# Decoder kernel on eight cores: TensorE order and throwaway matmuls in L0x; block-scaled weights rounded by TensorE sums instead of VectorE and GpSimd

### What does this kernel compute?

```python
x = x + _L0_xattn_ref(_layernorm(x), ctx, ...)
x = x + _L0_ffn_ref(_layernorm(x), ...)
...
x = x + _L1_ffn_ref(_layernorm(x), w_gate, w_up, w_down)

def _quantize_elem(x, ebits, mfrac, max_norm):
    ax = jnp.abs(x)
    priv = jnp.floor(jnp.log2(jnp.where(ax == 0, 1.0, ax)))
    priv = jnp.maximum(priv, float(-2 ** (ebits - 1) + 2))
    scale = jnp.exp2(priv - mfrac)
    return jnp.clip(jnp.round(x / scale) * scale, -max_norm, max_norm)

def _quantize_mx(x, ebits, mfrac, emax_elem, max_norm):   # blocks of 32 on the last axis
    amax = jnp.max(jnp.abs(xb), axis=-1, keepdims=True)
    sexp = jnp.floor(jnp.log2(jnp.where(amax == 0, 1.0, amax))) - emax_elem
    scale = jnp.exp2(jnp.clip(sexp, -127.0, 127.0))
    return (_quantize_elem(xb / scale, ebits, mfrac, max_norm) * scale).reshape(x.shape)

def _q_act(x): return _quantize_mx(x, 2, 3.0, 2.0, 7.5)
def _q_w(w):   return _quantize_mx(w, 2, 1.0, 2.0, 6.0)
gate, up = (jnp.einsum('bsh,oh->bso', _q_act(x), _q_w(w)) for w in (w_gate, w_up))
out = jnp.einsum('bsh,oh->bso', _q_act(jax.nn.silu(gate) * up), _q_w(w_down))
```

### What does the change do?

The rounding moves to TensorE: it sums, in PSUM, a constant c per element (bf16), the weight (fp32), and minus c. ScalarE makes the sizes |w| in bf16 from which VectorE takes block maxima and c by 16-bit passes; ScalarE also copies the rounded values back as bf16, and VectorE clips these. The host lays each run of blocks so that the 32 elements of a block are apart and the blocks are adjacent. Pieces are handled in pairs (six rounds), buffers and banks change with that, and GpSimd keeps only the norms' powers and its later work. In L0x TensorE's order of matmuls is altered and 16 throwaway matmuls are added to the 6 that stand between its scores and the 4 ahead of them; in L0F, L1 and L1x there are fewer throwaway matmuls.

```diff
-        FILL = {"L0x": 4, "L0F": 8, "L1": 7, "L1x": 5, "L2": 7, "L2x": 1, "L2F": 1, "L3": 7, "L3q": 4, "L3x": 7, "L3F": 8}
+        FILL = {"L0x": 4, "L0F": 2, "L1": 0, "L1x": 3, "L2": 7, "L2x": 1, "L2F": 1, "L3": 7, "L3q": 4, "L3x": 7, "L3F": 8}
         FILL_MAXIMA = {"L0x": 6}
         FILL_EXP = 2
-        FILL_DOWN = {"L1": 7, "L1x": 4, "L2": 0, "L3": 7}
+        FILL_DOWN = {"L1": 0, "L1x": 1, "L2": 0, "L3": 7}
...
                 most(0, range(4))
                 w.wait_ge(*at("identR"))
-                warm(psum[2], FILL_MAXIMA["L0x"])
+                warm(psum[2], 6)
+                most(1, (0, 1))
+                warm(psum[2], 4)
+                most(1, (2,))
+                warm(psum[2], 3)
                 carry(0)
-                most(1, (0, 1))
-                most(1, (2,))
                 turn_max(0)
+                w.wait_ge(*at("l0xq", 3))
+                warm(psum[7], 2)
                 most(1, (3,))
                 less_high(0)
                 most(2, (0,))
+                warm(psum[7], 2)
                 scores(0, range(4))
+                warm(psum[2], 2)
+                most(2, (1,))
+                warm(psum[2], 1)
                 carry(1)
-                most(2, (1,))
                 turn_max(1)
                 most(2, (2,))
                 less_high(1)
                 most(2, (3,))
+                warm(psum[3], 2)
                 scores(1, (0, 1))
...
-                mx_weight(4)
+                mx_turn(1)
                 seed("L1", (4, 1, 2, 3, 0))
                 scores("L1", kT)
                 softmax_values("L1")
+                mx_round(3)
+                mx_turn(2)
                 down("L1", "l1o", [("oT", "L1", c) for c in range(2)], oT, l1o)
...
+                mx_turn(3)
                 seed("L1x")
                 scores("L1x", kTx)
                 softmax_values("L1x")
+                mx_round(5)
                 q8_weight(1)
-                for i in range(7, 9):
-                    mx_weight(i)
+                mx_turn(4)
...
+                    if half == 0:
+                        mx_turn(0)
+                mx_round(1)
                 bk = residual("L0F", 3)
...
-            def mx_weight(i):
-                n, k = MXW[i]
-                bk = take(mx_bank(i), "mxT", n, k)
-                w.wait_ge(*at("mxo", "w", n, k))
-                bb = bk[:, 0:256].bitcast(BF)
-                for q in range(4):
-                    to = q % 2 * 256 + q // 2 * 128 if n < 2 else q * 128
-                    i_ = e.transpose(bb[:, to:to + 128], mxq[i % 2][:, q * 128:q * 128 + 128], identb[:, :])
-                i_.then_inc(*inc("mxTz", n, k))
+            def mx_round(j):
+                n, k0 = j // 2, 2 * (j % 2)
+                for k in (k0, k0 + 1):
+                    bk = take(MXP[j][k - k0], "mxv", j)
+                    c = mxw[n % 2][:, 512 * k:512 * k + 512]
+                    w.wait_ge(*at("mxc", n))
+                    w.wait_ge(*at("nidentb"))
+                    mm(bk[:, :], identb[:, :], c, start=True)
+                    mm(bk[:, :], ident[:, :], mxraw[:, 2048 * n + 512 * k:2048 * n + 512 * k + 512])
+                    mm(bk[:, :], nidentb[:, :], c, stop=True).then_inc(*inc("mxP", j))
+            def mx_turn(j):
+                n, k0 = j // 2, 2 * (j % 2)
+                bb = take(MXZ[j], "mxT", j)[:, :].bitcast(BF)
+                w.wait_ge(*at("mxk", j))
+                for k in (k0, k0 + 1):
+                    for q in range(4):
+                        to = q % 2 * 512 + (2 * (k - k0) + q // 2) * 128 if n < 2 else (4 * (k - k0) + q) * 128
+                        i = e.transpose(bb[:, to:to + 128], mxw[n % 2][:, 512 * k + q * 128:512 * k + q * 128 + 128], identb[:, :])
+                i.then_inc(*inc("mxTz", j))
...
-                for i in range(9, 12):
-                    mx_weight(i)
+                mx_turn(5)
...
-            for i in range(2):
-                mx_weight(i)
+            mx_round(0)
             l0f()
+            mx_round(2)
             l1()
-            for i in range(5, 7):
-                mx_weight(i)
             q8_weight(0)
+            mx_round(4)
             l1x()
...
+                e.activation(nidentb[:, :], ident[:, :], ACT.Copy, scale=-1.0).then_inc(*inc("nidentb"))
...
+                mx_sizes(0)
                 high(0)
...
-            def mx_weight(i):
-                n, k = MXW[i]
-                bb = psum[mx_bank(i)][:, 0:256].bitcast(BF)
-                w.wait_ge(*at("mxTz", n, k))
+            def mx_sizes(n):
+                w.wait_ge(*at("load", "mxraw", n))
+                if n == 2:
+                    w.wait_ge(*at("mxTz", 1))
+                for half in range(2):
+                    o_ = 1024 * half
+                    e.activation(mxw[n % 2][:, o_:o_ + 1024], mxraw[:, 2048 * n + o_:2048 * n + o_ + 1024], ACT.Abs,
+                                 scale=2.0 ** 22 * (1 - 2.0 ** -9)).then_inc(*inc("mxA", n))
+            def mx_rounded(j):
+                n, k0 = j // 2, 2 * (j % 2)
+                w.wait_ge(*at("mxP", j))
+                for k in (k0, k0 + 1):
+                    e.copy(mxw[n % 2][:, 512 * k:512 * k + 512], psum[MXP[j][k - k0]][:, :]).then_inc(*inc("mxv", j))
+            def mx_turned(j):
+                n, k = j // 2, j % 2
+                bb = psum[MXZ[j]][:, :].bitcast(BF)
+                w.wait_ge(*at("mxTz", j))
                 if n < 2:
-                    i_ = e.copy((mgT, muT)[n][:, :, k * 256:k * 256 + 256], cut(bb, 2))
+                    i_ = e.copy((mgT, muT)[n][:, :, k * 512:k * 512 + 512], cut(bb, 2))
                 else:
-                    i_ = e.copy(mdT[:, 4 * (k % 2):4 * (k % 2) + 4, k // 2 * 128:k // 2 * 128 + 128], cut(bb, 4))
-                i_.then_inc(*inc("mxT", n, k))
+                    i_ = e.copy(mdT[:, :, k * 128:k * 128 + 128], cut(bb, 8))
...
             ready(ACT.Silu)
-            for i in range(2):
-                mx_weight(i)
+            mx_sizes(1)
+            mx_rounded(0)
             hT_copy("L0F")
-            for half in range(2):
-                silu(E[:, half * 512:half * 512 + 512], 4 + 2 * half, 512, ("gate0", half, 0), ("silu0", half))
-            for i in range(2, 4):
-                mx_weight(i)
+            silu(E[:, 0:512], 4, 512, ("gate0", 0, 0), ("silu0", 0))
+            mx_turned(0)
+            silu(E[:, 512:1024], 6, 512, ("gate0", 1, 0), ("silu0", 1))
+            mx_rounded(1)
             ready(ACT.Exp)
+            mx_rounded(2)
             hT_copy("L1")
             x_copy("L0F")
             q_copy("L1", 1)
             v_copy("L1", 3)
-            mx_weight(4)
+            mx_turned(1)
+            mx_sizes(2)
             attend("L1")
-            for i in range(5, 7):
-                mx_weight(i)
+            mx_rounded(3)
+            mx_turned(2)
             q8_weight(0)
+            mx_rounded(4)
             hT_copy("L1x")
             x_copy("L1")
             q_copy("L1x", 1)
+            mx_turned(3)
             attend("L1x")
             ready(ACT.Silu)
+            mx_rounded(5)
             q8_weight(1)
-            for i in range(7, 9):
-                mx_weight(i)
+            mx_turned(4)
             oT_copy("L1x")
             x_copy("L1x")
             w.wait_ge(*at("hqTz"))
             for half in range(2):
                 silu(E[:, half * 512:half * 512 + 512], 1 + 2 * half, 512, ("mxg", half, 0), ("mxsilu", half))
             ready(ACT.Exp)
-            for i in range(9, 12):
-                mx_weight(i)
+            mx_turned(5)
...
             def mx_blocks(n):
-                kc, least, top = 1.5 * 2.0 ** 22, 2.0 ** -100, 6.0
-                a, hi, lo = (mxbs[n % 2][:, j, :] for j in range(3))
-                w.wait_ge(*at("load", "mxraw", n))
-                if n > 1:
-                    w.wait_ge(*at("mxu", "w", n - 2, 3, 3))
-                for k in range(4):
-                    src = mxraw[:, 2048 * n + 512 * k:2048 * n + 512 * k + 512]
-                    e.tensor_reduce(a[:, 16 * k:16 * k + 16], src.rearrange("p (n k) -> p n k", k=32), AX, ALU.max,
-                                    apply_absolute_value=True).then_inc(*inc("mxb", n, 0))
+                nb = 8 if n < 2 else 16
+                groups = 64 // nb
+                run, least = 16 * nb, 2.0 ** -78
+                most = cut(gq[:, :], groups)
+                sizes = cut(mxw[n % 2][:, :], groups)
+                a, c0, hi, lo = (mxb[n % 2][:, j, :] for j in range(4))
+                w.wait_ge(*at("mxA", n))
+                e.tensor_tensor(most[:, :, 0:run], sizes[:, :, 0:run], sizes[:, :, run:2 * run], ALU.max).then_inc(*inc("mxm", n, 0))
+                for level in range(1, 5):
+                    run //= 2
+                    w.wait_ge(*at("mxm", n, level - 1))
+                    e.tensor_tensor(most[:, :, 0:run], most[:, :, 0:run], most[:, :, run:2 * run], ALU.max
```

(139 more changed lines are left out.)

### What does the profiler show before the change?

How to read it: one execution, slowest core, us unless ns; L and a number is a source line. 1 busy time by engine, 2 the same in 40 slices (tenths; PEclk the granted TensorE clock), 3 DMA queues, 4 the chain that set the end, 5 groups by cost and what they waited for, 6 DMA issues and landing times.

```text
span 242.4 us, 4477 instructions; the slowest of 8 cores (239.8 to 242.4 us)
## 1 busy us (share of the span) xinstructions
PE 214.3 (88%) x1905; PEld 166.5 (69%) x1906; DVE 147.3 (61%) x294; ACT 70.2 (29%) x158; POOL 56.5 (23%) x59
## 2 busy tenths in 40 slices
PE   7987999998989798888248899988999999998985
PEld 4864654476958785784113589977999986784784
DVE  2377727966859965887999344543192646494511
ACT  2253542615322032263151203144211301161020
POOL 4010000456557300640471510000023500000000
PEclk9999755899999799999875999999999999999999
DMA  5999999569947000049200000070000000000000
GB/s 99 283 303 349 339 338 270 190 175 300 325 149 260 3 4 3 0 110 296 96 1 0 3 0 3 3 260 0 3 0 3 0 0 0 3 3 0 0 3 23
DMA packets 7402, 25.43 MB, mean 105 GB/s; under 512 B 1571, under 2 KB 4803, under 8 KB 5973
## 3 DMA queue, kind: packets, MB, share of 16 engines
q1 hardware_dynamic: 7382, 25.15, 33.2%
HBM read 24.99 MB, written 0.16 MB: 104 GB/s over the span
## 4 chain that ended last, share of the span: by engine, by line
PE 59%; DVE 16%; issue 12%; POOL 6%; ACT 3%; DMA 2%; SPq 0%; POOLq 0%; DVEq 0%
PE bank L270 58%; POOL mxw L1584 3%; POOL mxq L1586 2%; DMA w<-in_w 2%; DVE h L1148 2%; DVE mxw L1337 1%; POOL rstd L1579 1%; DVE ng L1196 1%; DVE mxw L1342 1%; DVE x L1316 1%; DVE mxb L1316 1%; ACT hT L908 1%; DVE mxw L1339 1%; DVE stats L1141 1%; PE bank L291 1%
## 5 line engine op out<-in xcount | busy, mean ns | idle before, releaser
L1584 POOL TENSOR_TENSOR mxw<-mxw 128x512 f32<-128x512 f32 x12 | 21.0, 1746 | 47.2 <-DVE mxw L1342 47.2
L1579 POOL TENSOR_TENSOR rstd<-mv,mhalf 128x1 f32<-128x1 f32 x12 | 6.6, 550 | 103.2 <-DVE mv L1144 103.2
L270 PE MATMUL bank<-identb 128*128 128x512 bf16 x103 | 27.2, 402 | 0.0
L270 PE MATMUL bank<-hT,w 128*128 128x128 f32 x172 | 22.4, 292 | 2.5 <-ACT hT L908 1.8
L270 PEld LDWEIGHTS bank<-hT,w 128*128 128x128 f32 x172 | 21.3, 205 | 3.9 <-issue 2.3
L270 PE MATMUL bank<-ident,ng 128*128 128x128 f32 (+1 forms) x192 | 20.4, 320 | 2.6 <-DVE ng L1228 1.5
L270 PEld LDWEIGHTS bank<-ident,ng 128*128 128x128 f32 (+1 forms) x192 | 17.7, 172 | 4.5 <-DVE ng L1228 1.7
L270 PEld LDWEIGHTS bank<-identb 128*128 128x128 bf16 x103 | 10.1, 104 | 11.1 <-issue 2.6
L908 ACT COPY hT<-bank 128x128 f32<-128x128 f32 x22 | 4.8, 270 | 40.2 <-PE bank L291 40.2
L1586 POOL TENSOR_TENSOR mxq<-mxw 128x512 bf16<-128x512 f32 x12 | 15.9, 1324 | 0.9
L979 ACT ACTIVATE E<-bank 128x512 f32<-128x512 f32 x16 | 9.6, 597 | 20.2 <-PE bank L270 20.2
(11 more groups left out here) (261 smaller groups left out, 424.4 us busy)
## 6 DMA issues: line engine op xcount, KB each, us to landing
w2f<-in_w2f SPq DMA_DIRECT2D x1, 4104.0 KB, 19.2
mxraw<-in_mx SPq DMA_DIRECT2D x3, 1024.0 KB, 18.7
w0f<-in_w0f SPq DMA_DIRECT2D x3, 1024.0 KB, 13.9
w<-in_t SPq DMA_DIRECT2D x3, 768.0 KB, 7.4
w<-in_w SPq DMA_DIRECT2D x1, 2048.0 KB, 29.3
w0f<-in_w2f SPq DMA_DIRECT2D x1, 2048.0 KB, 9.0
mxraw<-kernels SPq DMA_DIRECT2D x1, 2048.0 KB, 11.7
w<-in_w SPq DMA_DIRECT2D x4, 256.0 KB, 5.0
```

The lines of the kernel that those rows point to most:

```text
L270: return e.matmul(out, lhsT, rhs, start=start, stop=stop, skip_group_check=True)
L1579: e.tensor_tensor(rstd[:, :], mv[:, 1:2], mhalf[:, :], ALU.pow).then_inc(*inc("rstd", L))
L1584: e.tensor_tensor(u, u, c, ALU.add).then_inc(*inc("mxp", *key))
```

### What were the times without the change?

| | us |
|---|---|
| median of 3 runs (lowest to highest) | 245.49 (245.31 to 245.93) |
| profiled execution, its own time | 244.21 |
| its span on the slowest core (eight cores: 239.8 to 242.4) | 242.4 |
| busy: TensorE, VectorE, ScalarE, GpSimd | 214.3, 147.3, 70.2, 56.5 |
| granted TensorE clock, mean over the span, core 2 | 0.936 |
| a ScalarE pass over 128x512 (silu, exponential) | 0.60 |
| 7 throwaway matmuls, bf16, 512 columns, at 70 us | 1.68 |
| 16 fp32 matmuls of 256 columns (down projection of L0F) | 3.62 |

### What happened to the run time?

New time over old: 1.075, so slower.

| | us |
|---|---|
| before, median of 4 executions (lowest to highest) | 245.42 (245.31 to 245.93) |
| changed, median of 4 executions (lowest to highest) | 263.63 (262.24 to 264.63) |
| ratio, 95% interval | 1.075 (1.069 to 1.081) |
| profiled execution, its own time; its span on the slowest core | 264.63; 262.8 |

The account below looks back on a forecast made before the run. In L0x half-clock TensorE was on the chain, with VectorE's maxima and ScalarE's exponentials the next limit. Terms: -4 + 4.4 - 0.8 - 1.5 + 2.5 - 5.5 = -4.9 us, giving 240.6 us, range 235.0 to 246.3.

Parts of the forecast that it names:

- L0x, minus 4 us at 2.4 GHz: L0x: throwaway matmuls fill TensorE's early idle time, lifting the half clock; 4 us back, not 8.
- L0F, plus 4.4 us on ScalarE and TensorE: L0F: ScalarE's sizes and copies ahead of hT, plus 2.5 net; TensorE's round of sums before the down projection, 1.9.
- minus 0.8 because GpSimd no longer holds up the norm of L1: Norm of L1: GpSimd's rounding, 1.26 us, no longer holds it up; minus 0.8 us.
- L1 and L1x, plus 1.0 in all (minus 1.5, plus 2.5): L1's maxima no longer wait behind weight maxima, minus 1.5; in L1 and L1x ScalarE's extra copies delay oT, plus 2.5.
- L1F, minus 5.5 us: L1F: without VectorE's weight steps ahead of the gate and steps slowed while GpSimd works, minus 5.5 us.
- The rival that was named: L0x: clock falls anyway, 16 added matmuls cost 4 us; with L0F's 4.4 us, 248.5 us; slower given 0.14.

Follow-up runs that it names:

- the L0x part alone: Kernel before with only L0x's new matmul order, banks and 16 added throwaway matmuls, old weight rounding: 259.55 us, against 263.23 us for the kernel before.

### Why was the prediction wrong?

**The main cause of the measured 18 us: the granted clock of some cores went to 0.81, and the change did not have to be there for it.** In the profiled execution of the changed kernel four cores ran at 0.81 from 146 us to the end and took 261.7 to 262.8 us; the other four took 242.6 to 246.7. The measured comparison set four executions of the changed kernel, all with such cores, beside four of the kernel before, none of which can have had them, by their times of 245.31 to 245.93 us. Timed again on three more occasions, the unaltered kernel before took 263.23, 263.19 and 263.9 us, with cores at 0.81 in 7 of 7, 7 of 11 and 10 of 11 executions, and a trace of it shows one pair of cores at 0.81 from 59 to 219 us. This is the step of the prediction that failed first: its sum had no term for cores that run at 0.81, since the rows it was made from show only 1.00, 0.50 and mixtures of the two. Page "TensorE: Matmul & The Clock Gate" of the Trainium skill (Part 1, "Seeing it yourself") tells of a peak-current limiter that takes the clock to 13/16, 0.8125, once three cores of a die run dense matmuls. The level agrees with the traces here. The scope doesn't: the page has the whole die, and here it was pairs of cores, 0 and 1 at 0.84 mean clock while 2 and 3 had 0.936 and 0.922. Nor does the length: the page has it last as long as the load, and in three traces it ended after 160 us, in one of them with TensorE still busy for 17.61 of the next 19 us. Where they differ, the measurement decides.

**Did the change make it likelier?** This stays open. Counting every execution, 16 of 18 of the changed kernel and 27 of 36 of the kernel before were touched, which is to say had a core at 0.81; where both ran unaltered in the same rounds it was 12 of 14 and 17 of 22. With the L0x part alone 40 of 48 cores were touched, without the throwaway matmuls 12 of 48, and 24 of 56 of the kernel before beside them. That would fit a clock that answers to load, but on the next two chips the changed kernel had 38 of 112 cores at it (34%) and the kernel before in the same rounds 48 of 176 (27%), too near to call. Why the first comparison fell 4 to 0 is not known.

**Like with like, the change costs about 3 us, where 4.9 us of gain were forecast.** On the same chip, executions without 0.81 took 247.8 and 248.4 us against 243.6 to 246.4, and free cores 244.55 against 241.4 us. Where both are touched it is 269.3 against 263.9 us. So steps of the sum failed besides. Taken one by one, by the medians of each stage over eight cores free of 0.81:

- L0x, minus 4 us at 2.4 GHz: right in cause, and near in size. The granted clock at 36 to 39 us rose from 0.50 to 1.00, and the stage shrank from 36.9 to 32.4 us. The size owes something to luck: the forecast halved 8 us because the clock might fall again, which it didn't, and half of the gain belongs to the other part of the change. With the new L0x and the old rounding the stage took 34.6 us, because VectorE's weight steps stood ahead of the output.
- L0F, plus 4.4 us on ScalarE and TensorE, and minus 0.8 because GpSimd no longer holds up the norm of L1, which falls in the same stage: plus 3.6 forecast, plus 4.8 measured, 1.2 too small. The wait of that norm did go (0.74 us before, 0.07 after). ScalarE's 1.89 us of sizes and 0.96 us of copies stood ahead of hT in place of 0.96 us of turned copies, plus 1.9 where 2.5 had been forecast; a round of sums took 2.6 us, where 1.9 had been estimated; and turning the weights took 0.45 us of TensorE, for which there was no term. The rest isn't accounted for. On three of eight cores it was plus 6.4: after TensorE's wait for ScalarE, 2.03 us long instead of 0.97, their clock fell (0.57 at 56 to 60 us). The forecast had no term for that either.
- L1 and L1x, plus 1.0 in all (minus 1.5, plus 2.5): measured minus 0.5 for L1 and plus 2.7 for L1x, 1.2 too small. A round of sums and its two copies (1.07 us) came onto the path, and in L1x a turned copy of 0.93 us stood ahead of the scores and another 1.07 us of rounded copies ahead of the copy of the 8-bit weights. The minus 0.5 flatters the change: against the three cores of the kernel before whose clock stayed up in L1 (21.7 us) it is plus 0.9.
- L1F, minus 5.5 us: measured minus 0.8. This is the largest miss of the sum. What the forecast named was right: the gate started as soon as silu had ended, and with the write of the rounded activations put back in order (the weights keep the new order, so only the time counts) the stage took 15.4 us against 21.6 before, minus 6.2. What failed is that the sum gave the activations no cost: the layout that makes 16-bit maxima of weights quick has the activations written 8 or 16 elements apart, and each such step went from 0.69 to 2.30 us (0.43 to 1.29 us on 256 columns), three steps in all and 4.1 us together. Page "SBUF — State Buffer" of the Trainium skill ("The DMA port swizzle", the note on cachelines) says that accesses which cross to a new 16-byte line each time pay a penalty. A step of 8 bf16 elements is such a line, and of 16 is two, and the trace agrees that such a write pays: 3.1 to 3.4 ns more for each element, (2.30 - 0.69) / 512 and (1.29 - 0.43) / 256. The page counts a step of 8 bf16 elements as still free; here it cost the 3.4 ns, and the measurement decides. That the lines are the cause isn't shown by a run of its own.
- L2 had no term and took 0.4 us more, the tail of a clock that fell at the end of L1F: with the write in order L2 took 20.7 us on all cores, as before.
- The rival that was named, a clock that falls in L0x all the same, didn't come: the 16 matmuls held it. Without them all eight cores fell to 0.50 at 28 to 32 us, and the changed kernel's L0x took 32.6 to 37.9 us by how soon the clock came back.

### What carries over to other kernels?

Before the median of an eight-core kernel is explained, look at span and granted clock of each core: a few cores at 0.81 for 160 us cost about 20 us here, six times what the change itself did, and the unaltered kernel must be seen without it or with it on the same chip. When data are laid out anew to make one engine's pass quick, follow every other tile that has to take the same order, and cost its reads and writes at the new step. Work moved from an idle engine (GpSimd) to the ones on the path (TensorE, and ScalarE's copies) was paid for here, 4.8 us in L0F and 2.7 in L1x. And where TensorE is made to wait longer, look at its clock behind the gap on every core, as the slowest one sets the time.

### What did the runs show of the hardware?

- A granted clock of 0.81 came to pairs of cores and went again: from 57 to 217 us with the L0x part alone and in a trace of the changed kernel on a third chip, from 59 to 219 us in the kernel before. In L1F of the kernel before, where TensorE was busy for 0.61 of 4 us at 128 to 132 us, the clock of such a core fell on to 0.50, and from 136 us on it was at 0.81 again, not at 1.00. In the profile of the measured comparison 0.81 came at 146 us and outlasted the kernel, so less of it was paid there: 263.6 us against 269 us on the other chips.
- A gap in TensorE's work left the clock up on some cores and not on others. Busy for 2.0 of 4 us at 52 to 56 us, core 1 kept 1.00 and core 2 had 0.57 in the next 4 us. Without the added throwaway matmuls TensorE was busy for 2.4 to 3.1 of 4 us at 20 to 24 us, and all eight cores fell to 0.50; core 4 was back at 1.00 before 36 us and core 0 after 42 us, though both were busy for 4.00 of 4.00 us in between. With them, at 3.96 to 4.00 of 4 us, all cores kept 1.00.
- VectorE, writing bf16 elements 32 bytes apart, took 2.30 us for 128x512 instead of 0.69, and 16 bytes apart 1.29 us for 128x256 instead of 0.43.
